# First batch of the second cross-attention prepared inside the rest of layer 0, with diagonals, key products and job order changed

## The edit

Batch 0 of cross-attention 1 is loaded, normed, split and turned inside the rest of layer 0, in buffers that stay (layer 0's own buffers move to the other side of the memory); batch 1's context is loaded there too. In cross-attention 1, GpSimd makes the diagonals of a batch's first half of the heads between the second and the third row chunk of the next batch. In cross-attention 0, GpSimd splits the turned context of chunks 0 to 2 and the key weights into halves, and these key chunks are made in three passes of the rounded type; the jobs come in another order.

```diff
+JOB_ORDER = (("v", 0), ("v", 1), ("ctx_t", 0), ("v", 2), ("ctx_t", 1), ("v", 3), ("ctx_t", 2),
+             ("ctx_t", 3), ("k", 0), ("q", 0), ("k", 1), None, ("k", 2), ("k", 3))
 def job_at(n, s):
-    if n % 2 == 0:
-        what, c, b = ("v", s, b + 1) if s < CHUNKS else ("ctx_t", s - CHUNKS, b + 2)
-    elif s == 0:
-        what, c, b = "ctx_t", 3, b + 2
-    elif s <= CHUNKS:
-        what, c, b = "k", s - 1, b + 2
-    elif s == CHUNKS + 1 and b < CHUNKS:
-        what, c, b = "q", b, 0
+    job = JOB_ORDER[STEPS * (n % 2) + s]
...
@@ cross_attention_0, gpsimd @@
+            def split_context(c, b):
+                cols = quad_chunk(c, CTX)
+                pool.wait_ge(job_taken, number["ctx_t", c, b] + 1)
...
+                nc.gpsimd.tensor_copy(ctx_hi[:, cols], ctx_t[:, cols]).then_inc(ctx_high, 1)
+                pool.wait_ge(ctx_high, SPLIT_CHUNKS * (b - 2) + c + 1)
+                nc.gpsimd.tensor_tensor(ctx_lo[:, cols], ctx_t[:, cols], ctx_hi[:, cols].bitcast(F32), ALU.subtract).then_inc(ctx_split, 1)
             for n in range(OCTETS):
+                if n % 2 == 0 and n // 2 + 2 < BATCH:
+                    for c in range(SPLIT_CHUNKS):
+                        split_context(c, n // 2 + 2)
@@ cross_attention_0, tensor @@
                 elif what == "k":
-                    last = nc.tensor.matmul(scratch[:, 0:widths[c]], wk[:], ctx_t[:, quad_chunk(c, CTX)], start=True, stop=True)
+                    if c < SPLIT_CHUNKS:
+                        pe.wait_ge(wk_split, 1)
+                        pe.wait_ge(ctx_split, SPLIT_CHUNKS * (b - 2) + c + 1)
+                        for i, (weights, keys) in enumerate(((wk_hi, ctx_hi), (wk_hi, ctx_lo), (wk_lo, ctx_hi))):
+                            last = nc.tensor.matmul(scratch[:, 0:widths[c]], weights[:], keys[:, cols], start=(i == 0), stop=(i == 2))
+                    else:
+                        last = nc.tensor.matmul(scratch[:, 0:widths[c]], wk[:], ctx_t[:, cols], start=True, stop=True)
@@ rest_of_layer_0, sync @@
+            load_ctx(0, c_loaded)
+            sp.dma_start(first.weight[:], dram.L1_xattn_ln1_w.partition_broadcast(P)).then_inc(c_loaded, 16)
+            sp.dma_start(first.bias[:], dram.L1_xattn_ln1_b.partition_broadcast(P)).then_inc(c_loaded, 16)
             for e in range(TOK_TILES):
+                if e == 4:
+                    sp.wait_ge(c_xn, CHUNKS)
+                    load_ctx(1, c_next)
...
+            sp.wait_ge(c_next, 32)
@@ rest_of_layer_0, gpsimd, at the end of iteration t @@
+                if t == 1:
+                    context_factors()
+                elif t == 2:
+                    centred_context()
+                elif t == 3:
+                    weighted_context(0)
+                    weighted_context(1)
+                elif t == 4:
+                    split_first_queries()
+                    weighted_context(2)
+                elif t == 5:
+                    weighted_context(3)
+                    high_values()
+                elif t == 6:
+                    low_values()
@@ rest_of_layer_0, tensor @@
+                if t == TOK_TILES:
+                    pe.wait_ge(c_xn, CHUNKS)
+                    for c4 in range(CHUNKS):
+                        for i, (rows, col) in enumerate(key_tiles[4 * c4:4 * c4 + 4]):
+                            at = col - BANK * c4
+                            mm = nc.tensor.transpose(first_keys_bank(c4)[:, at:at + rows], first.xn[0:rows, 4 * c4 + i, :],
+                                                     g.consts[0:rows, C_IDENT:C_IDENT + rows])
+                        mm.then_inc(c_turned, 1)
@@ rest_of_layer_0, scalar: four copies of a chunk, two in iteration 8 and two in 9 @@
+                if t == TOK_TILES:
+                    high_keys(0)
+                    high_keys(1)
...
+                    if t == TOK_TILES + 1:
+                        high_keys(2)
+                        high_keys(3)
@@ rest_of_layer_0, vector @@
                 if t == 1:
                     take_fold(3)
+                    context_statistics()
...
+                if t == TOK_TILES + 1:
+                    for i in range(CHUNKS):
+                        low_keys(i)
@@ attend: the preparation ahead of the first pair @@
-        for n, what in enumerate(prepare):
-            job(what, n, 1, "start", 0, 0)
@@ cross_attention_1, dve_start @@
-            for i in range(FULL + 1):
-                statistics(dve, 0, i)
-            means(dve, 0, list(range(FULL + 1)))
-            dve.wait_ge(t.loaded, 32)
-            normed_rows(dve, nc.vector, 0, 0, True, t.waits)
-            for c in range(CHUNKS):
-                x_low(dve, c, 0, 0)
@@ cross_attention_1, pool_start, pool_prepare (ahead of the diagonals), pool_split (behind them) @@
-            factors(pool, 0)
-            split_queries(pool, 0, 0)
-            split_rows(pool, nc.gpsimd, 0, 0, True, t.pool_waits)
...
-            normed_rows(pool, nc.gpsimd, b, (m + 1) % 2, first, t.pool_waits)
+            centred_rows(pool, nc.gpsimd, b, t.pool_waits)
+            weighted_rows(pool, nc.gpsimd, b, range(2))
 
         def pool_split(pool, k, kind, m):
+            weighted_rows(pool, nc.gpsimd, 2 * k + m + 1, range(2, CHUNKS))
             split_rows(pool, nc.gpsimd, 2 * k + m + 1, (m + 1) % 2, kind == "first" and m == 0, t.pool_waits)
```

More of the change, by code:

```diff
@@ L171, in attend @@
     lay.allocate(own)
-    prepare = [j for j in lay.jobs[0] if j and j[0] not in ("norm", "out")]
-    table, base = number_jobs(lay.jobs, len(prepare))
+    table, base = number_jobs(lay.jobs, 0)
     own.table, own.base = table, base
@@ L1166, in scope, with first_batch_buffers @@
     return sb, pair, bank, sem, sems
+def first_batch_buffers(sb):
+    f, lat, keys = Named(), FULL + 1, CTX + SEQ
+    f.ctx, f.xn = sb("ctx_rows", [P, FULL + 1, D]), sb("ctx_normed", [P, lat + 1, D])
+    f.stats, f.mean_var = sb("ctx_stats", [P, FULL + 1, 6]), sb("ctx_mean_var", [P, FULL + 1, 2])
+    f.rstd, f.shift, f.half = (sb(n, [P, FULL + 1]) for n in ("ctx_rstd", "ctx_shift", "ctx_half"))
+    f.weight, f.bias = sb("ln1_w", [P, D]), sb("ln1_b", [P, D])
+    f.v_hi, f.v_lo = (sb(n, [P, lat + 1, D], F32R) for n in ("first_v_hi", "first_v_lo"))
+    f.x_hi, f.x_lo = (sb(n, [P, keys + 1], F32R) for n in ("first_x_hi", "first_x_lo"))
+    f.q_hi, f.q_lo = (sb(n, [P, HEADS * SEQ], F32R) for n in ("first_q_hi", "first_q_lo"))
+    return f
 def rest_0_buffers(sb):
@@ L1304, in rest_of_layer_0, with first_keys_bank @@
         f_turned, f_made = sem("f_turned"), sem("f_made")
+        c_loaded, c_pads, c_half, c_stat, c_aggr, c_eps, c_next = (sem(n) for n in ("c_loaded", "c_pads", "c_half", "c_stat", "c_aggr", "c_eps", "c_next"))
+        c_rstd, c_shift, c_centred, c_weighted, c_xn, c_q_high, c_q_split = (
+            sem(n) for n in ("c_rstd", "c_shift", "c_centred", "c_weighted", "c_xn", "c_q_high", "c_q_split"))
+        c_v_high, c_v_split, c_turned, c_x_high, c_x_low = (sem(n) for n in ("c_v_high", "c_v_split", "c_turned", "c_x_high", "c_x_low"))
+        first, LAT = g.first, FULL + 1
+        key_tiles = [(P if t < FULL else TAIL, P * t) for t in range(FULL + 1)] + [(TAIL, CTX)]
+        row_groups = [(P, slice(4 * c, 4 * c + 4)) for c in range(3)] + [(TAIL, slice(FULL, FULL + 1)), (SEQ, slice(LAT, LAT + 1))]
+        keys_end = [BANK, BANK, BANK, CTX + SEQ - 3 * BANK]
+        def first_keys_bank(c):
+            return (s_ps[:, 0], s_ps[:, 1], in_ps[:], qk_ps[:, P:])[c]
         f_copied, f_taken = ([sem(f"{what}{i}") for i in range(2)] for what in ("f_copied", "f_taken"))
@@ new lines, in centred_context, with weighted_context @@
+            def centred_context():
+                pool.wait_ge(c_shift, 1)
+                for i in range(FULL + 1):
+                    rows = key_tiles[i][0]
+                    nc.gpsimd.tensor_scalar(first.ctx[0:rows, i, :], first.ctx[0:rows, i, :], first.rstd[0:rows, i:i + 1],
+                                            first.shift[0:rows, i:i + 1], ALU.mult, ALU.add).then_inc(c_centred, 1)
+            def weighted_context(c):
+                n, rows, tiles = (4, P, slice(4 * c, 4 * c + 4)) if c < 3 else (1, TAIL, slice(FULL, FULL + 1))
+                w, bias = (v[0:rows].unsqueeze(1).broadcast_to([rows, n, D]) for v in (first.weight, first.bias))
+                pool.wait_ge(c_loaded, 64)
+                pool.wait_ge(c_centred, 4 * c + n)
+                nc.gpsimd.tensor_tensor(first.ctx[0:rows, tiles, :], first.ctx[0:rows, tiles, :], w, ALU.mult).then_inc(c_weighted, 1)
+                pool.wait_ge(c_weighted, c + 1)
+                if c == 3:
+                    pool.wait_ge(rows_done, 1)
+                    pool.wait_ge(c_pads, 6)
+                    nc.gpsimd.tensor_copy(first.xn[0:SEQ, LAT, :], g.lat_rows[:, 0, :])
+                nc.gpsimd.tensor_tensor(first.xn[0:rows, tiles, :], first.ctx[0:rows, tiles, :], bias, ALU.add).then_inc(c_xn, 1)
@@ new lines, in split_first_queries, with high_values @@
```

(46 more changed lines are left out.)

158 lines of the change are left out of this document (86 added, 72 removed).

## The computation

```python
# layer 0: tokens attend to the context, 16 heads of 8
x = x + L0_xattn(layernorm(x), ctx, ctx)
x = x + L0_attn(layernorm(x))          # causal attention with rotary positions
x = x + L0_ffn(layernorm(x))           # 8 experts, the best two for each token
# layer 1: 16 heads of 64
x = x + L1_xattn(ctx, layernorm(x))
x = x + L1_attn(layernorm(x))          # decayed sums
x = x + L1_ffn(layernorm(x))           # piecewise linear gelu, fixed point

def L0_xattn(q_in, ctx, _):
    q, k, v = q_in @ wq + bq, ctx @ wk + bk, ctx @ wv + bv
    return softmax(q k^T / sqrt(8)) v @ wo + bo            # per head

def L1_xattn(ctx, latents):
    xn, latn = layernorm(ctx) * w1 + b1, layernorm(latents) * w2 + b2
    k, v = split(concat([xn, latn], rows) @ Wkv)           # 1601 + 64 keys
    return softmax((latn @ Wq) k^T / 8) v @ Wo             # per head
```

## Baseline

| what | value |
|---|---|
| time, median of 3 | 1756.41 us (1752.18 to 1757.27) |
| time of the profiled execution | 1755.67 us |
| span of the profiled execution | 1753.7 us |
| TensorE products busy | 1594.2 us, 91% |
| VectorE busy | 1264.4 us, 72% |
| ScalarE busy | 955.0 us, 54% |
| GpSimd busy | 603.8 us, 34% |
| TensorE busy in 100 to 540 us (cross-attention 0) | 415.58 of 440 us |
| TensorE busy in 720 to 756 us (between the layers) | 4.35 of 36 us |
| TensorE busy in 860 to 1590 us (cross-attention 1) | 715.19 of 730 us |
| mean granted TensorE clock | 0.963 of full speed |

### Its profile

The page is one execution under the profiler, slowest core; times in us unless marked ns, Lnnn a source line. Parts: engine busy times, 40 slices in busy tenths (PEclk is TensorE's granted clock), DMA queues, the critical chain, the costliest instruction groups (busy, mean ns, idle before and its releaser), DMA issues. The chain is left out here.

```text
span 1753.7 us, 34517 instructions
## 1 busy us (share of the span) xinstructions
PE 1594.2 (91%) x13452; PEld 1399.0 (80%) x13452; DVE 1264.4 (72%) x2838; ACT 955.0 (54%) x1788; POOL 603.8 (34%) x855
## 2 busy tenths in 40 slices
PE   6999999999997899379999999999999999999964
PEld 4766766767666788269999999999999999999843
DVE  7677767676673777367777777787777877777587
ACT  3565655655653344146556566666665566656442
POOL 2001000110101222154665455744666455743110
PEclk8999999999998999679999999999999999999986
DMA  6534545435320011211010000001010010000000
GB/s 161 144 98 93 136 123 116 95 98 128 76 58 1 1 73 73 94 51 31 20 32 19 26 32 20 32 13 32 20 32 31 14 32 20 32 1 1 1 3 9
DMA packets 32689, 90.90 MB, mean 52 GB/s; under 512 B 8552, under 2 KB 17424, under 8 KB 32528
## 3 DMA queue, kind: packets, MB, share of 16 engines
q1 hardware_dynamic: 32528, 88.71, 19.1%
HBM read 40.43 MB, written 8.91 MB: 28 GB/s over the span
## 5 line engine op out<-in xcount | busy, mean ns | idle before, releaser
L389 DVE TENSOR_TENSOR c_p_lo<-c_turn_ps,c_p_hi 128x512 fp32r<-128x512 f32 x384 | 264.3, 688 | 170.3 <-ACT c_p_hi L338 167.2
L338 ACT ACTIVATE c_p_hi<-c_turn_ps 128x512 fp32r<-128x512 f32 x384 | 228.4, 595 | 233.7 <-PE c_turn_ps L246 232.5
L1027 DVE TENSOR_REDUCE a_chunk_max<-a_side_ps 128x1 f32<-128x512 f32 (+1 forms) x416 | 260.8, 665 | 96.0 <-PE a_side_ps L778 95.7
L356 ACT ACTIVATE c_prob<-c_score_ps,c_neg_max 128x836 f32<-128x836 f32 (+1 forms) x256 | 245.3, 958 | 41.3 <-DVE c_neg_max L427 39.5
L2353 PE MATMUL c_pv_ps<-c_p_hi,c_v_lo 128*128 128x256 f32 (+1 forms) x896 | 261.1, 291 | 0.0
L380 DVE TENSOR_REDUCE c_chunk_max<-c_score_ps 128x1 f32<-128x836 f32 (+2 forms) x384 | 257.1, 721 | 4.7 <-PE c_score_ps L276 4.7
L246 PE MATMUL c_turn_ps<-consts,c_prob 128*128 128x128 f32 (+1 forms) x1792 | 246.9, 275 | 11.5 <-DVE c_p_lo L389 11.3
L2354 PE MATMUL c_pv_ps<-c_p_hi,c_v_hi 128*128 128x256 f32 (+1 forms) x896 | 250.3, 279 | 0.0
L2355 PE MATMUL c_pv_ps<-c_p_lo,c_v_hi 128*128 128x256 f32 (+1 forms) x896 | 250.1, 279 | 0.0
L938 ACT ACTIVATE a_prob<-a_st_ps 128x1024 f32<-128x1024 f32 (+1 forms) x224 | 214.1, 959 | 53.5 <-PE a_st_ps L762 52.8
L246 PEld LDWEIGHTS c_turn_ps<-consts,c_prob 128*128 128x128 f32 (+1 forms) x1792 | 206.3, 140 | 33.4 <-DVE c_p_lo L389 18.7
(11 more groups left out here) (337 smaller groups left out, 2804.7 us busy)
## 6 DMA issues: line engine op xcount, KB each, us to landing
a_stack<-a_k_hi SPq DMA_DIRECT2D x128, 200.1 KB, 4.2
a_stack<-a_k_lo SPq DMA_DIRECT2D x64, 200.1 KB, 4.2
a_ctx<-in_ctx_dram SPq DMA_DIRECT2D x16, 768.0 KB
c_ctx<-in_ctx_dram SPq DMA_DIRECT2D x16, 768.0 KB
absorbed_queries<-b_q_out SPq DMA_DIRECT2D x16, 512.0 KB, 3.3
c_q_raw<-absorbed_queries SPq DMA_DIRECT2D x16, 512.0 KB, 3.3
w<-in_L_ffn_w_dram SPq DMA_DIRECT2D x2, 512.0 KB
fold_raw<-in_L_xattn_Wkv_dram SPq DMA_DIRECT2D x2, 512.0 KB
```

The costliest lines, as they stand in the source:

```text
L338: last = nc.scalar.activation(p_hi[u][:, 4 * c:4 * c + 4, P * j:P * j + P], turn_ps[c % 2][:].rearrange("p (t q) -> p t q", t=4), ACT.Copy)
L356: nc.scalar.activation(prob[s % 2][:, probs_of[c]], score_ps[:, cols], ACT.Exp, bias=neg_max[:, s % 2:s % 2 + 1], accum_out=sums[:, (s // ...
L389: last = nc.vector.tensor_tensor(p_lo[u][part], turn_ps[c % 2][:].rearrange("p (t q) -> p t q", t=4), p_hi[u][part].bitcast(F32), ALU.subt ...
L1027: nc.vector.reduce_max(out, rows, AX_X).then_inc(side_taken, 1)
```

## On the chip

Run time went down by 3.2%.

| | before | after |
|---|---|---|
| median of 4 runs | 1756.44 us (1752.18 to 1757.27) | 1699.2 us (1698.2 to 1700.84) |
| ratio of the runs | 1 | 0.968, 95% interval 0.9665 to 0.9695 |
| time of the profiled execution | 1755.67 us | 1699.72 us |
| span of the profiled execution | 1753.7 us | 1697.7 us |

The changed kernel is 57 us faster. 1712 us was forecast, with a range from 1699 to 1729: the time lies 0.2 us inside its lower end.

A forecast was written before the change was run, and what follows sets the result against it. TensorE was taken to bound the first attention, with nothing overlapping between the layers. From the kernel before at 1756.44 us, -28.8 + 7 - 12 - 6 - 8 + 4 = -44 us gave 1712 us, range 1699 to 1729.

The forecast's parts named there:

- The gap: Between the layers: with batch 0 already prepared, scores start 0.8 us behind the next part's start, taking 28.8 us off.
- The work moved into layer 0: Rest of layer 0: batch 0's statistics, transposes, copies and subtractions cost 7 us; GpSimd's share falls into its idle time.
- Diagonals: Second attention: TensorE's waits for GpSimd's diagonals should go with two row chunks ahead of them instead of four, 12 us saved.
- Three passes for a key chunk: First attention: three passes take 0.86 us against 1.02 to 1.12, saving 0.16 for each of 42 chunks, 6 us.
- Order of the jobs: First attention: other work between keys that waited saves about 14 times 0.6 us, 8 us.
- Waits that come back: 4 us taken back from the savings for waits that move to VectorE or GpSimd.
- The way to a slower kernel: First attention: late last-key transfers and GpSimd's split cost over 3.5 us in each of 14 batches, about 1765 us; slower: 0.03.

## Review

### Why the forecast direction was right and the gain too small

The main cause: batch 0 of the second attention was prepared with no other work beside it. TensorE stood nearly still (4.35 us of work) for 35.5 us between its last product of layer 0 and the first scores of the second attention. The change spreads that work over iterations of layer 0 in which the other engines had idle time (GpSimd worked for 31 of 117.5 us in seven of them, and for 57 of 119.5 after the change), and the gap is 6.7 us. With the three smaller parts of the change alone the kernel took 1726.4 us (ratio 0.9846), so the preparation is worth about 29 of the 57 us. The other 27 to 28 us are 14.4 us in the first attention and 13.5 us in the second, by the two profiles.

- **The gap, forecast -28.8 us, measured -28.8 us.** The scores were put 0.8 us behind the start of the part's instructions; they start 0.66 us behind it. What is left is the last stores and the barrier, which the change doesn't touch.
- **The work moved into layer 0, forecast +7 us, measured +1.3 us: this term was mis-sized.** It counted statistics, transposes, copies and subtractions as if TensorE waited for a good part of them. The 1.3 us is a sum of three: +3.4 us in the first two iterations, +2.1 in the seven behind them, -4.2 in the end.
  - The first and the last of these go with TensorE's granted clock (0.83 before and 0.76 after; 0.76 before and 1.00 after). Profiled a second time, the changed kernel spent 36.1 us instead of 42.4 in the first two iterations, at a clock of 0.89, and 18.8 instead of 17.3 in the end, at 0.91. So the net 1.3 us is in part luck, good to about 3 us either way.
  - The transposes stand where TensorE had waited 1.7 us before, and 14 of them take about 1.6 us; the wait left there is 0.3 us.
  - The statistics of 3.9 us (the 2.61 us that the forecast names are their first instruction) cost nothing that shows. Moved to the first iteration, with 21 transposes that nobody reads put into TensorE's waits in both kernels, to keep its clock up, they left the ratio at 0.9653 against 0.9656, each good to 0.2%.
  - The 2.1 us are a price of GpSimd's share, which the forecast took to fall into idle time at no cost to others. VectorE's copies and norms take up to 1.3 and 1.8 us instead of 0.22 and 0.34 while an instruction of GpSimd is under way. Two iterations became 0.4 and 1.7 us longer, with a wait of TensorE of 1.5 us for VectorE in the longer. This is read from the traces; no run tests it alone.
- **Diagonals, forecast -12 us, measured -13.5 us.** GpSimd makes them ahead of the last two row chunks, which take it 3.8 us, and TensorE's wait of up to 1.7 us is gone. One in four distances between denominator products fell from 29.5 to 27.6 us, seven times, in both profiles of the changed kernel. With the diagonals alone put back, the second attention took 915.3 us against 897.5 and 901.1 in two profiles, and 11.9 us of these waits were recorded again.
- **Three passes for a key chunk, forecast -6 us, measured -7.9 us.** With one pass put back alone, the first attention took 490.9 us against 483.0: 0.19 us for each of 42 chunks instead of 0.16. The forecast compared durations, which overlap the work behind them: 0.86 us for three passes, 1.02 to 1.12 for the one product. By their starts three passes hold TensorE for 0.70 us, and the one float32 product for about 0.89, an estimate (0.70 + 0.19). Both durations were too long by nearly the same, so the difference came out. The Trainium skill, "FP8 and Floating Point Precision", section "TensorE Precision Notes", says that true float32 is four passes through the array; the estimate of 0.89 us against 0.70 for three is near to that (four would be 0.93).
- **Order of the jobs, forecast -8 us, measured -7.8 us.** With the old order put back alone, the first attention took 490.8 us and TensorE waited 9.3 us again for the low halves of the keys, in 13 cases.
- **Waits that come back, forecast +4 us: not there.** This was a reserve without a row behind it. The only new wait of TensorE in the first attention is 2.8 us for the key transfers, and the 14.4 us that the first attention gained are net of it. The way to a slower kernel, late transfers at 3.5 us a batch, was real in kind and small: 3 recorded waits of at most 1.2 us. (14 batches at 3.5 us are 49 us, which gives 1761 us and not the 1765 of that case.)

The terms that were off, 5.7 us for the moved work, 4 us of reserve and 2.5 us in the smaller parts (1.5 in the second attention, 0.4 in the first, 0.6 ahead of it), make 12.2 of the 12.8 us between 1712 and 1699.2.

Since single stretches differ by 2 to 4 us between two profiles of the changed kernel, the small ones of these differences say little; the 5.7 us and the reserve are most of the miss.

A reason that fell: 14 unread transposes near the end of layer 0's rest, on the kernel before, were to save 3 to 4.5 us by keeping the clock up. They stood with a higher clock there (0.91 instead of 0.76) and an end of 18.8 instead of 21.5 us, but the first two iterations took 1.6 us more in that profile and the middle 1.5, and the time of the kernel did not move: the ratio was 0.9998 (0.9985 to 1.0011).

What stays open: undoing a single part cost up to 4 us more in the median than its own stretch shows. By the ratios the three small parts cost 12, 10.5 and 18 us when each is undone alone, about 40 us together, but give only 27 us when they are put on the kernel before. The granted clock of the executions is a likely reason (0.976 in the shortest with one pass put back, 0.969 to 0.973 in the rest); no run shows it.

### What to carry to other kernels

Look for the border between two parts where everything stands still, and ask which of the first work behind it depends on nothing ahead of it; it can go into idle time of the other engines for much less than its own length. Look then for instructions of VectorE that get longer beside the new work of GpSimd, though nobody waits for GpSimd: that was the price here. A helper engine that serves two consumers in program order should serve the one with the nearer deadline in the middle of its long job, not behind it. Where jobs share one buffer, put other work between two of the kind whose release takes longest.

### What the runs showed of the hardware

The granted clock of TensorE in a stretch with short waits differed between two executions of one program. In the first two iterations of the rest of layer 0 it was 0.76 and 0.89, and they took 42.4 and 36.1 us. The means between 0.5 and 1 are mixtures of the two levels, 1.2 and 2.4 GHz: worked out from them, the lower level was granted for about 20 of the 42.4 us and for 8 of the 36.1. Ahead of this stretch TensorE had waited 2.6 us for the start of the part, and inside it, for the normed rows, 2.6 and 1.5 us in the first profile (2.3 and 1.5 in the second). The Trainium skill, "TensorE: Matmul & The Clock Gate", section "What's actually happening", says of the start of a kernel that the number of products run at the low level varies from run to run; these two profiles show the like in the middle of a kernel.

Putting 21 unread transposes into these waits raised the clock to 0.91 in the kernel before and in the changed one, and made both faster: ratio 0.9975 (0.9965 to 0.9985) for the kernel before. For the changed kernel, with earlier statistics as well, it was 1693.95 against 1700.04 us on one chip. The same page of the Trainium skill, section "HAM oscillation — how this bites in real kernels", says that a long enough wait between bursts of products throttles the engine, and that the work behind the wait starts slow. The traces agree in kind: with the waits filled, the clock was higher. A higher clock in a stretch is not yet a shorter kernel: with 14 transposes near the end the clock of the end was 0.91 instead of 0.76, and the ratio stayed at 0.9998.

An instruction of VectorE can take several times as long beside one of GpSimd. A copy of 64x128 float32 within the on-chip memory took 0.21 to 0.22 us alone and up to 1.33 us with a GpSimd product or subtraction of 128x512 (1.28 us) under way; the norm of 128x128 took 0.34 us alone, 1.85 beside a subtraction of 128x1024 (2.37 us).
